# The lists of the last two groups are made ahead of the first layer's work in a graph network of five layers

### What is the reference?

```python
x = _layernorm(x + L0(x, adj))   # two attention layers (0 and 1), then an MLP on [x, h1, h2]
x = _layernorm(x + L1(x, adj))   # mean over the neighbours (layer 2)
x = _layernorm(x + L2(x, adj))   # attention (layer 3)
x = _layernorm(x + L3(x, adj))   # attention (layer 4)

def attention(h, adj, W, a):     # the attention layers, in short
    Wh = h @ W
    e = leaky_relu((Wh @ a1)[:, None] + (Wh @ a2)[None, :])
    return softmax(where(adj > 0, e, NEG)) @ Wh
```

### Which lines change?

In turn 15 the list of group 14 is made one step earlier: its bases and first matrices with the sorting (step 0), the second matrices at step 1, the indices at step 2, ahead of the other work of those steps; the finishing of group 11 and the scoring of group 13 move from step 2 to step 3, behind the decoding of group 15. In turn 16 the whole list of group 15 is made at step 0, ahead of the first layer's work. TensorE's products for these lists move with them. Odd groups' one-hot in layer 0 goes to a second buffer in the words of the weights, and `indices` waits only for the group before the last.

```diff
--- before.py
+++ after.py
@@ -454,6 +454,9 @@
                 return head_feat[:, f, :, :]
             return feat[:, f, 0:BODY.chunks, :] if f < 2 else more_feat[:, f - 2, :, :]
 
+        def slots_of(l, g):
+            return w[:, WT:WT + NE * SLOTS // 2].bitcast(BF16).rearrange("p (e s) -> p e s", s=SLOTS) if l == 0 and g % 2 else q
+
         def own_row(g, j, main, others):
             return others[:, j - IN_MAIN, :] if form_of(g) is HEAD and j >= IN_MAIN else main[:, j, :]
 
@@ -839,23 +842,30 @@
                 for g in range(TURNS):
                     lists, scored, added, turned = g - 1, g - 2, g - 3, g - 5
                     fold_tile(g * UT + 1)
+                    if g == NGR:
+                        list_base(lists)
+                        list_rows(lists, 0)
+                        list_rows(lists, 1)
                     if has(turned):
                         turn(1, turned, turned % 2, Sparse)
                         if has(added):
                             pe.wait_ge(edge_in, added + 1)
                         product(1, turned, turned % 2, Sparse)
-                    if has(lists):
+                    if has(lists) and g < NGR:
                         list_base(lists)
                     fold_tile(g * UT + 2)
+                    if g == NGR - 1:
+                        list_rows(lists, 0)
+                        list_rows(lists, 1)
                     if has(added):
                         pe.wait_ge(fs_ready, added + 1)
                         if added > 0:
                             pe.wait_ge(epi_done, added)
                         sums(form_of(added), lambda j: own_row(added, j, rows0f, rest_rows_f), lambda e: fs0[:, e, :])
-                    if has(lists):
+                    if has(lists) and g < NGR - 1:
                         list_rows(lists, 0)
                     fold_tile(g * UT + 3)
-                    if has(lists):
+                    if has(lists) and g < NGR - 1:
                         list_rows(lists, 1)
                     if has(scored):
                         pe.wait_ge(st_ready, scored + 1)
@@ -1405,11 +1415,11 @@
                 llink(dve.tensor_copy(lstb[:, 0, :, :], lst))
                 llink(dve.tensor_tensor(lstb[:, 1, :, :], lst, lstb[:, 0, :, :], ALU.subtract))
 
-            def matrices(g, pair):
+            def matrices(g, pair, done):
 
                 if pair == 0 and g > 1:
                     dve.wait_ge(um_mm, g - 1)
-                dve.wait_ge(keys_ready, min((g + 1) * UT + 2 + pair, NT))
+                dve.wait_ge(keys_ready, done)
                 for k in (2 * pair, 2 * pair + 1):
                     if k > 0:
                         dve.wait_ge(mf_ready, g * UT + k)
@@ -1425,7 +1435,7 @@
                     o.then_inc(mf_ready, 1)
                 dve.wait_ge(mf_ready, g * UT + 2 * pair + 2)
 
-            def indices(g):
+            def indices(g, done):
 
                 form, c = form_of(g), form_of(g).chunks
                 ne = bass.ds(chunks_before(g), c)
@@ -1441,31 +1451,36 @@
                     dve.tensor_tensor(slot[:, at + old:at + c], posc[:, 0:c - old], rows[:, old:c, SLOTS + 2], ALU.subtract)
                 llink(dve.tensor_tensor(slot[:, at:at + old], posc[:, 0:old], rows[:, 0:old, SLOTS], ALU.subtract))
                 all3 = [P, c, SLOTS]
-                if g > 0:
-                    dve.wait_ge(q_ready, g)
-                dve.tensor_tensor(q[:, 0:c, :], iota[:, 0:SLOTS].unsqueeze(1).to_broadcast(all3),
+                if g > 1:
+                    dve.wait_ge(q_ready, g - 1)
+                qg = slots_of(0, g)[:, 0:c, :]
+                dve.tensor_tensor(qg, iota[:, 0:SLOTS].unsqueeze(1).to_broadcast(all3),
                                   slot[:, ne].unsqueeze(2).to_broadcast(all3), ALU.is_equal).then_inc(q_made, 1)
                 dve.wait_ge(q_made, g + 1)
-                dve.wait_ge(keys_ready, min((g + 2) * UT, NT))
-                llink(dve.tensor_tensor(oh[:, 0:c, :], q[:, 0:c, :], rows[:, :, 0:SLOTS], ALU.mult))
+                dve.wait_ge(keys_ready, done)
+                llink(dve.tensor_tensor(oh[:, 0:c, :], qg, rows[:, :, 0:SLOTS], ALU.mult))
                 llink(dve.tensor_reduce(idx1[:, 0:c], oh[:, 0:c, :], AX, ALU.add))
                 llink(dve.tensor_scalar(idx1, idx1, 1.0, float(N), ALU.max, ALU.min))
                 dve.tensor_scalar(idx[:, ne], idx1[:, 0:c], -1.0, None, ALU.add).then_inc(lists_ready, 1)
 
+            PARTS = {NGR - 1: [(0, 1), (2,), (3,), ()], NGR: [(0, 1, 2, 3), (), (), ()]}
+
             def lists_part(g, k):
 
-                if k == 0:
-                    list_count.start(g * LISTS + heads_before(g) * (HEAD_LISTS - LISTS), 0,
-                                     HEAD_LISTS if form_of(g) is HEAD else LISTS)
-                    candidates()
-                    sorted_lists(g)
-                if k == 1:
-                    based(g)
-                    matrices(g, 0)
-                if k == 2:
-                    matrices(g, 1)
-                if k == 3:
-                    indices(g)
+                done = min((g + 1) * UT + k + 1, NT)
+                for part in PARTS.get(g + 1, [(0,), (1,), (2,), (3,)])[k]:
+                    if part == 0:
+                        list_count.start(g * LISTS + heads_before(g) * (HEAD_LISTS - LISTS), 0,
+                                         HEAD_LISTS if form_of(g) is HEAD else LISTS)
+                        candidates()
+                        sorted_lists(g)
+                    if part == 1:
+                        based(g)
+                        matrices(g, 0, done)
+                    if part == 2:
+                        matrices(g, 1, done)
+                    if part == 3:
+                        indices(g, done)
 
             def judged():
 
@@ -1592,7 +1607,7 @@
                 dve.wait_ge(gathered[f % 2], all_gathered(l, i))
                 c = form_of(g).chunks
                 all4 = [P, c, SLOTS, 3]
-                dve.tensor_tensor(qv[:, 0:c, :, :], q[:, 0:c, :].unsqueeze(3).to_broadcast(all4),
+                dve.tensor_tensor(qv[:, 0:c, :, :], slots_of(l, g)[:, 0:c, :].unsqueeze(3).to_broadcast(all4),
                                   feat_of(l, g, f)[:, :, C + 2:C + 5].unsqueeze(2).to_broadcast(all4),
                                   ALU.mult).then_inc(q_ready, 1)
 
@@ -1696,25 +1711,29 @@
                             code_keys(t, k, k % 2)
                         for f in first_of(t):
                             take_products(0, f)
+                        if has(lists) and (g == NGR or g == NGR - 1 and k > 0):
+                            lists_part(lists, k)
                         if k == 0:
                             if has(out_of):
                                 summed(0, out_of)
                             if has(added):
                                 self_scores(0, added)
                                 edge_inputs(0, added, added % 2)
-                            if has(lists):
+                            if has(lists) and g < NGR:
                                 lists_part(lists, 0)
                         if k == 1:
                             if has(added):
                                 scaled(added, added % 2)
                                 self_weights(0, added)
-                            if has(lists):
+                            if has(lists) and g < NGR - 1:
                                 lists_part(lists, 1)
                             if has(turned):
                                 take_products(1, turned, Sparse, True)
-                        if k == 2:
-                            if has(lists):
-                                lists_part(lists, 2)
+                        if k == 2 and has(lists) and g < NGR - 1:
+                            lists_part(lists, 2)
+                        if k == 3 and g == NGR - 1:
+                            decoded(g)
+                        if k == (3 if g == NGR - 1 else 2):
                             if has(out_of):
                                 post_first(0, out_of)
                             if has(scored):
@@ -1724,11 +1743,11 @@
                             if has(scored):
                                 sparse_count.start(0, scored, 20)
                                 row_max(0, scored)
-                            if has(lists):
+                            if has(lists) and g < NGR - 1:
                                 lists_part(lists, 3)
                             if lists == NGR - 1:
                                 judged()
-                            if has(g):
+                            if has(g) and g < NGR - 1:
                                 decoded(g)
 
             def sparse(l):
```

### What did one profiled run look like?

The page is one execution under the profiler, slowest core; times in us unless marked ns, Lnnn a source line. Parts: engine busy times, 40 slices in busy tenths (PEclk is TensorE's granted clock), DMA queues, the critical chain, the costliest instruction groups (busy, mean ns, idle before and its releaser), DMA issues.

```text
span 2286.0 us, 40197 instructions
## 1 busy us (share of the span) xinstructions
PE 1621.5 (71%) x12173; PEld 1350.2 (59%) x12236; DVE 1602.7 (70%) x7023; ACT 1152.7 (50%) x2215; POOL 1364.8 (60%) x1420
## 2 busy tenths in 40 slices
PE   5557777777777547888885766564887876777765
PEld 3324454454445436887874766553887775777765
DVE  3558888888888744788865644544687876577765
ACT  5567777777776005565552221121555543555553
POOL 3033443442343567777755777777777776777773
PEclk8768788777878555666665555555555555555555
DMA  9999999999997121222211222222222222222221
GB/s 365 310 376 416 411 405 402 410 407 399 405 405 296 22 34 29 33 37 34 36 27 30 37 33 37 36 36 35 31 37 37 36 33 36 31 36 36 35 36 20
DMA packets 131921, 337.51 MB, mean 148 GB/s; under 512 B 76749, under 2 KB 76749, under 8 KB 98734
## 3 DMA queue, kind: packets, MB, share of 16 engines
q1 hardware_dynamic: 87854, 286.41, 33.0%
q0 software_dynamic: 43840, 48.49, 13.4%
HBM read 321.38 MB, written 13.40 MB: 146 GB/s over the span
## 4 chain that ended last, share of the span: by engine, by line
POOL 34%; DMA 27%; issue 16%; PE 13%; DVE 5%; ACT 5%; POOLq 0%; DVEq 0%; SPq 0%; ACTq 0%
DMA adjq<-adj 25%; POOL adjq L589 19%; POOL arena L589 14%; PE ps L821 8%; PE ps L665 2%; ACT arena L1069 2%; ACT arena L1040 1%; PE ps L679 1%; ACT arena L1052 1%; PE ps L801 1%; DMA adjq<-table,arena 1%; DMA table<-tab 1%; PE ps L886 1%; PE ps L811 1%; DVE arena L1595 0%
## 5 line engine op out<-in xcount | busy, mean ns | idle before, releaser
L589 POOL DMA_INDIRECT arena<-table,arena x682 | 675.8, 991 | 634.6 <-DVE arena L1453 303.2
L589 POOL DMA_INDIRECT adjq<-table,arena x688 | 671.2, 976 | 252.0 <-issue 207.6
L1040 ACT ACTIVATE arena<-adjq 128x2048 bf16<-128x2048 int32 x256 | 489.0, 1910 | 201.4 <-DMA adjq<-adj 200.7
L821 PE MATMUL ps<-adjq,arena 128*128 128x66 f32 x1968 | 428.5, 420 | 137.2 <-ACT arena L1069 79.8
L821 PEld LDWEIGHTS ps<-adjq,arena 128*128 128x128 f32 x1968 | 420.4, 330 | 144.5 <-ACT arena L1069 84.7
L821 PE MATMUL ps<-arena 128*128 128x66 f32 x1836 | 338.0, 372 | 86.2 <-ACT arena L1069 43.3
L821 PEld LDWEIGHTS ps<-arena 128*128 128x128 f32 x1836 | 331.1, 284 | 93.4 <-ACT arena L1069 47.3
L1562 DVE TENSOR_SCALAR arena<-arena 128x128 bf16<-128x128 bf16 x1536 | 373.4, 278 | 3.7 <-issue 3.6
L1069 ACT ACTIVATE arena<-arena 128x128 f32<-128x128 bf16 x1152 | 341.6, 386 | 4.8 <-ACT arena L988 0.4
L762 PE MATMUL ps<-arena 128*128 128x512 bf16 (+2 forms) x1729 | 309.7, 350 | 14.8 <-issue 14.5
L1052 ACT ACTIVATE arena<-ps 128x1024 bf16<-128x1024 bf16 (+1 forms) x150 | 139.9, 989 | 289.3 <-PE ps L886 287.2
(11 more groups left out here) (194 smaller groups left out, 2136.7 us busy)
## 6 DMA issues: line engine op xcount, KB each, us to landing
adjq<-adj SPq DMA_DIRECT2D x256, 1024.0 KB, 8.8
table<-tab SPq DMA_DIRECT2D x80, 138.0 KB, 3.4
adjq<-table,arena POOLq DMA_INDIRECT x688
arena<-table,arena POOLq DMA_INDIRECT x682
arena<-x_turned SPq DMA_DIRECT2D x1, 2048.0 KB, 21.7
nodes<-x SPq DMA_DIRECT2D x1, 2048.0 KB, 25.7
result<-nodes SPq DMA_DIRECT2D x16, 128.0 KB, 2.1
w<-weights SPq DMA_DIRECT2D x1, 346.8 KB
```

The source lines that it names most:

```text
L589: pool.indirect_dma_start(feat_of(l, g, g % 4)[:, e, :], None, rows, bass.IndirectOffsetOnAxis(ap=idx[:, at:at + 1], axis=0)).then_inc(gat ...
L821: mm = pe.matmul(ps[:, 6, k * TC:(k + 1) * TC], row(j), edges(e), start=first, stop=last)
L1040: act.activation(ab[:, b, r * QC:(r + 1) * QC], adjq[:, r, :], ACT.Copy, accum_out=rs[:, bass.ds(t, 1), r]).then_inc(converted, 1)
```

### How fast was the old version?

| what | value |
|---|---|
| median of 3 runs | 2284.46 us |
| lowest, highest | 2283.59, 2295.3 us |
| the profiled execution's own time | 2287.7 us |
| its span in the trace | 2286.0 us |
| busy share: TensorE, VectorE, ScalarE, GpSimd | 71%, 70%, 50%, 60% |
| DMA over the first 13 of 40 slices | 9 or more tenths busy, 296 to 416 GB/s |
| granted TensorE clock, mean over the span | 0.637 |

### Did it help?

About level: a run takes 0.33% more time than it did.

| | before | after |
|---|---|---|
| median, 8 runs each on the same chip | 2285.85 us | 2296.04 us |
| lowest, highest | 2283.59, 2295.3 us | 2288.17, 2299.64 us |
| span of the profiled execution | 2286.0 us | 2294.3 us |
| granted TensorE clock over the span | 0.637 | 0.641 |

The ratio is 1.0033, with a 95% interval of 1.0023 to 1.0043: the changed kernel is 0.33% slower, 7.5 us. The medians stand 10.2 us apart (0.45%), just above the interval's upper end of 9.8 us. Of the eight runs after, two took 2288.2 and 2288.7 us and six 2295.1 to 2299.6; of those before, seven took 2283.6 to 2286.7 and one 2295.3.

What follows compares the result with a forecast made beforehand. Layer 1's table bounds, behind two chains: gathers (shortened) and VectorE/TensorE's scaled, sums, first_rows (lengthened). 19.5 - 3.5 - 4.7 - 2.3 = +9 us, less 2 for overlapping waits, gave 2291 us; range 2276 to 2300.

Steps and rivals of the forecast that it cites:

- both gathers would start earlier: First layer's last groups: list 14 ready some 7 us before 750.83, group 15's gather some 5 us before 785.75.
- wait 4 us for the product of group 14's bases: Turn 15: `based(14)` ahead of tile 62's cut, its matrix product ending at 723.97, VectorE there at 719.9, 4 us idle.
- the fold of tile 63 would be 3 us late: Turn 15, after the wait for the bases' product: the fold of tile 63 comes late by 3 us more.
- `scaled(13)` would end 19.5 us later: Turn 16: group 15's whole list ahead adds about 12.5 us; `scaled(13)`, at 759.41, ends some 19.5 us later, `sums(13)` with it.
- 10.5 us of it would be given back: VectorE: waits of 3.48 us (group 14's gather) and 4.73 us (group 15's) vanish, 2.3 us of indices(15) no longer follow row_max(14).
- 2 us should come off the sum of 9: Taken off the +9 us total for waits that overlap, giving 2291 us.
- The other side: If gathers stay binding, `scaled(13)` delayed under 10 us: group 15's gather and the table about 9 us earlier, 2275 us.

### Why was the prediction right?

The measured outcome is 7.5 us more (ratio 1.0033, interval 1.0023 to 1.0043; 10.2 us by the medians), where 6.5 us more was forecast. The main cause: with the bases, matrices and indices of group 15's list ahead of the first layer's work, and the bases of group 14 ahead of the cut of tile 62, VectorE reaches `scaled(13)` at 778.14 us instead of 759.41. The `sums`, `first_rows` and `edge_scores` behind it follow in order. Before, VectorE made the bases and matrices of list 15 while TensorE ran `sums(13)`; now it makes them ahead of it and then waits 6.63 us for `sums(13)`. That chain had about 11 us to spare against the gathers, and it was made about 19 us late. With the list's order of before and only the indices of group 15 brought forward to stand behind `sums(13)` and ahead of `first_rows(14)`, so that `scaled(13)` isn't delayed, the kernel took 2284.8 us against 2290.75 of before, ratio 0.9972 (interval 0.9961 to 0.9982), with the same second buffer. The earlier gather alone pays; the delay of `scaled(13)` turns it into a loss.

Point by point:

- That both gathers would start earlier was forecast (7 and 5 us) and is so: 742.90 against 750.83, and 780.36 against 785.75. Group 15's was to wait for `scaled(13)` and no longer for its list; the trace names that releaser, after 14.27 us idle.
- That VectorE would wait 4 us for the product of group 14's bases, as it reaches `based` before TensorE has made it: 4.13 us. That the fold of tile 63 would be 3 us late: VectorE waited 2.55 us for it.
- That `scaled(13)` would end 19.5 us later: it is 18.7 us later by the clock of the trace, 19.3 counted from the start of group 13's gather. The part of turn 15 alone (only group 14's list moved) made `sums(13)` 5.4 us late and that of turn 16 alone (only group 15's) 11.3 us, each counted so and against a kernel with the second buffer alone; forecast were 7 and 12.5. On top of turn 16, turn 15 adds 7.3 us: VectorE waits 4.13 us there for the product of the bases, against 2.25 us with turn 15 alone.
- That 10.5 us of it would be given back by the 3.48 and 4.73 us waits for gathers and by 2.3 us of indices that no longer stand between: with turn 16 alone 11.3 us of delay cost 0.3 at `edge_scores(15)`, and with both turns 19.0 cost 8.2. The difference is 10.8 to 11.0 us in both. Turn 15 alone gives back only 3.3 of its 5.4 us, as group 15's gather still starts behind `row_max(14)` there and is still waited for, 5.04 us. So at `edge_scores(15)` the halves don't add: 2.1 and 0.3 us alone, 8.2 together. The times can't show it: 4.4 us (1.4 to 7.1) and 1.8 us (0.5 less to 3.9 more) alone, both with the second buffer in them, and 7.5 (5.3 to 9.8) together.
- That 2 us should come off the sum of 9 for waits that overlap was not read from anything. `edge_scores(15)` came 7.6 us later by the trace (8.2 from group 13's gather), so most of the 9 arrived. The store of the table that follows took 4.46 us instead of 5.80, and layer 1's gathers came only 6.2 us later; but the first store of the result came 8.7 us later and the span was 8.3 us longer. The 7.5 us of the ratio lie 1 us from the forecast, the 10.2 us of the medians 3.7. That the total is this near is in part luck: the term taken off was a guess.
- The other side, 2275 us if the delay of `scaled(13)` stayed under 10 us: its condition wasn't met by the change, but the kernel with the indices alone moved shows that side, at 6.4 us less than before where 9 was put down. A delay under 10 us isn't enough by itself: with turn 15 alone it was 5.4 us, group 15's gather started no earlier, and nothing was gained. The 2275 us also lay outside the stated range, which began at 2276.

The Trainium skill (PSUM — Partial Sum Buffer, Engine vs sequencer instructions) says that the queues of ScalarE, VectorE and GpSimd are "strict FIFO" and that matmuls keep program order. For VectorE the traces agree: in the changed kernel GpSimd was through with group 14's gather at 766.09 us, and `edge_scores(14)` waited for no gather and still ran only at 792.90 us. It stands behind `scaled(13)` at 778.14 and behind `first_rows(14)`, which waited for `sums(13)`.

What stays open: the second buffer alone measured 1.8 us more than before, with an interval from 0.5 less to 4.1 more, so it may have a share in the 7.5. In the changed kernel a shorter store of the table (4.46 us against 5.80) made layer 1's gathers less late than the products ahead of them, and by the first store of the result that was gone again. The kernel with turn 15 alone shows the same: a store of 3.50 us against 5.78 with the second buffer alone, layer 1's last gathers no later, and the first store of the result 2.6 us later. Why the gain is lost in the layers is not shown.

### What carries over to other kernels?

Where two chains meet, first write down how long each waits for the other. Here the sums' chain waited 3.5 and 4.7 us for gathers and held 2.3 us of indices that could leave it; against these 10.5 us (11 as measured), a delay of 11.3 us left nothing of the gain on the other chain, and one of 19 us made a loss of it.

When work is moved ahead on an in-order engine, look at the place that it leaves. The bases and matrices of the last list had filled the time of a 10 us matmul stretch. Moved ahead of what feeds that stretch, they delayed it, and VectorE then stood idle under it for 6.6 us.

Move only the piece that the other chain waits for, and put it where the engine idles anyway: 2.3 us of index work in the place of a 3.5 us wait for a gather gained 6.4 us, while the whole lists moved ahead lost 7.5. Look at the halves of a change together and apart: a delay of 11.3 us alone came to 0.3 us where the chains meet, one of 5.4 us alone to 2.1, and both together to 8.2.

### What did the runs show of the hardware?

- The build went at another pace from one measurement to the next. Group 13's gather began at about 708 us in the first two traces and at 712 to 714 us in the four of the experiments, in which that part of the order is the same, and the kernel before took 2285.85 and 2290.75 us. That is most of the effect looked for, so only ratios within one measurement are used. Whether it goes by the chip isn't shown.
- TensorE was granted 0.77 of its clock from 700 to 750 us and 0.50 from 750 to 786 us, before and after alike; it was busy for 17.00 us of the latter stretch before and for 15.13 after. At 0.50, the lower of its two levels (1.2 GHz), one `sums` takes about twice as long: 10.06 us for group 13 at 761.37 us, and 5.33 us for group 12 with the same 46 matmuls at 730.92 us, where the granted clock from 730 to 736 us was 0.96.
- The last store of layer 1's table, 138 KB, took 5.80 us before, 5.78 with the second buffer alone and 5.45 with the indices alone moved; in these three GpSimd's last gather instruction had ended 0.2 to 0.3 us earlier. It took 5.11 us with turn 16 alone (2.7 us behind the gathers), 4.46 us in the changed kernel (4.0 us behind) and 3.50 us with turn 15 alone (1.5 us behind). It was longest right behind gathers, but among the other three the order is not that of the gap; what sets its length isn't shown.
